# A second rounded copy of layer 1's rows in PSUM, one product bank for both layers, and layer 0's last products in the first tile

## What was changed

In layer 1 the rounded rows are written a second time, into bank 5, and VectorE subtracts that copy instead of the one in SBUF; ScalarE writes a copy only after VectorE has read the one before. Bank 5 was layer 1's second product bank, so all product parts of layer 1, except the last pair's behind the loop, now use bank 4. In layer 0 the last round of the loop is written out by itself: its four product parts stand after chunks 9, 12, 15 and 18 of the first tile, in place of one there and three in the second tile, and ScalarE's and VectorE's order follows. Layer 1's last round is written out too, in the same order as the others.

```diff
+    LAST_PRODUCT_AT = ({9: 0, 12: 1, 15: 2, 18: 3}, {}) if layer == 0 else PRODUCT_AT
...
-        high_ps = [m.bank(5), m.bank(7)]
-        AHEAD = 2 if layer == 0 else 0
-        assert SPLIT % 2 == 0
-        PRODUCT_BANKS = 1 if layer == 0 else 2
+        high_ps = [m.bank(5), m.bank(7)] if layer == 0 else [m.bank(5)]
+        AHEAD = len(high_ps)
+        assert SPLIT % AHEAD == 0
...
-            return m.bank(4 if b % 2 == 0 or layer == 0 and not last else 0 if layer == 0 else 5)
+            return m.bank(4 if b % 2 == 0 or not last else 0)
...
-                        high = high_ps[k % 2] if layer == 0 else rows_hi[:, k, :].bitcast(F32)
-                        nc.vector.tensor_tensor(rows_lo[:, k, :], of_chunk(dve, first, SPLIT_AT[k]), high, ALU.subtract
-                                                ).then_inc(split_lo, 1)
+                        nc.vector.tensor_tensor(rows_lo[:, k, :], of_chunk(dve, first, SPLIT_AT[k]), high_ps[k % AHEAD],
+                                                ALU.subtract).then_inc(split_lo, 1)
...
+                            if last:
+                                low_rows(v, 1, second, 0, 4)
+                                statistics(v, pair, 0, 4)
+                                low_rows(v, 1, second, 4, 6)
+                                read_sums(v, tiles(i, 0), 0)
...
+                        if layer == 0 and last:
+                            low_rows(v, 1, second, 6, SPLIT)
+                            low_rows(v + 1, 0, following, 0, EARLY)
+                            statistics(v, pair, 4, KM).then_inc(stats_done, 1)
...
-                    pe.wait_ge(product_out, HALVES * job + b + (1 if layer == 1 or b == 0 or not final else 0))
+                    pe.wait_ge(product_out, HALVES * job + b + (1 if b == 0 or not final else 0))
...
+                with pe.Fori(0, z.PAIRS - 1) as i:
+                    scatter_pair(i, PRODUCT_AT)
+                scatter_pair(z.PAIRS - 1, LAST_PRODUCT_AT)
...
-                nc.scalar.sem_inc(product_out, PRODUCT_BANKS)
+                nc.scalar.sem_inc(product_out, 1)
...
-                        if layer == 0:
-
-                            act.wait_ge(split_lo, SPLIT * (2 * v + h) + k + 1)
+
+                        act.wait_ge(split_lo, SPLIT * (2 * v + h) + k + 1)
                         act.wait_ge(landed, begin + (SPLIT_AT[k] + 1))
-                        high = nc.scalar.activation(rows_hi[:, k, :], of_chunk(act, first, SPLIT_AT[k]), ACT.Copy)
-                        if layer == 0:
-                            high = nc.scalar.activation(high_ps[k % 2].bitcast(F32R), of_chunk(act, first, SPLIT_AT[k]),
-                                                        ACT.Copy)
-                        high.then_inc(split_hi, 1)
+                        nc.scalar.activation(rows_hi[:, k, :], of_chunk(act, first, SPLIT_AT[k]), ACT.Copy)
+                        nc.scalar.activation(high_ps[k % AHEAD].bitcast(F32R), of_chunk(act, first, SPLIT_AT[k]), ACT.Copy
+                                             ).then_inc(split_hi, 1)
...
+                    act.wait_ge(weights_lo, 1)
+
...
+                        if layer == 0 and last:
+                            high_rows(begin, v, 0, first, 6, SPLIT)
+                            high_rows(begin1, v, 1, second, 0, 2)
+                            read_product(v, pair, 0)
+                            high_rows(begin1, v, 1, second, 2, 4)
+                            load_own(v, tiles(i, 1), 1)
+                            read_product(v, pair, 1)
+                            read_product(v, pair, 2)
+                            high_rows(begin1, v, 1, second, 4, 6)
+                            read_product(v, pair, 3)
+                            high_rows(begin1, v, 1, second, 6, SPLIT)
...
+                        if layer == 0 and last:
+                            high_rows(following_begin, v + 1, 0, following, 0, EARLY)
```

More of the change, by code:

```diff
@@ L561, in _ @@
                     nc.sync.sem_inc(ended, 1)
-                    sp.wait_ge(split_lo, 2 * SPLIT * z.PAIRS * groups + EARLY)
+                    sp.wait_ge(split_lo, 2 * SPLIT * z.PAIRS * groups + EARLY + AHEAD)
                     nc.sync.sem_inc(ended, 1)
@@ L617, in _ @@
                 nc.vector.sem_inc(stats_done, 1)
-                if layer == 0:
-                    nc.vector.sem_inc(split_lo, AHEAD)
+                nc.vector.sem_inc(split_lo, AHEAD)
                 if layer == 0:
@@ L720, in _, with pair_rows @@
                 low_rows(0, 0, dve.snap(first0, min_val=0, max_val=z.CHUNKS - WINDOW + 1), 0, EARLY)
-                with dve.Fori(0, z.PAIRS) as i:
+                def pair_rows(i, last):
                     with dve.Fori(0, groups) as g:
@@ L733, in _ @@
                             selection(v, 1, tiles(i, 1), second)
-                            low_rows(v, 1, second, 0, 3)
-                            read_sums(v, tiles(i, 0), 0)
-                            low_rows(v, 1, second, 3, 5)
+                            if last:
[3 more added lines that the diff above has]
+                                read_sums(v, tiles(i, 0), 0)
+                            else:
+                                low_rows(v, 1, second, 0, 3)
+                                read_sums(v, tiles(i, 0), 0)
+                                low_rows(v, 1, second, 3, 5)
                         else:
@@ L745, in _ @@
                         selection(v + 1, 0, tiles(next_pair, 0), following)
-                        if layer == 0:
+                        if layer == 0 and last:
+                            low_rows(v, 1, second, 6, SPLIT)
+                            low_rows(v + 1, 0, following, 0, EARLY)
+                            statistics(v, pair, 4, KM).then_inc(stats_done, 1)
+                        elif layer == 0:
                             statistics(v, pair, 0, 2)
@@ L759, in _ @@
                         dve.reg_mov(before, i)
+                with dve.Fori(0, z.PAIRS - 1) as i:
+                    pair_rows(i, False)
+                pair_rows(z.PAIRS - 1, True)
                 uses = dve.snap(groups * z.PAIRS)
@@ L791, in clear, with scatter @@
                                      skip_group_check=True)
-                def scatter(i, v, g, tile, h, between):
+                def scatter(i, v, g, tile, h, between, product_at):
                     tile_use = pe.snap(2 * v + h)
@@ L824, in scatter @@
                                 whole.then_inc(used, 1)
-                        if n + 1 in PRODUCT_AT[h]:
-                            product(v, PRODUCT_AT[h][n + 1])
+                        if n + 1 in product_at[h]:
+                            product(v, product_at[h][n + 1])
                 def turn(job, bank=None):
@@ L868, in _, with scatter_pair @@
                 cleared = pe.alloc_register(f"pe_cleared{layer}")
-                with pe.Fori(0, z.PAIRS) as i:
+                def scatter_pair(i, product_at):
                     pe.wait_ge(sums_done[0], i * groups + 1)
@@ L874, in _ @@
                         v = of_use(pe, i, groups, g)
-                        scatter(i, v, g, tiles(i, 0), 0, lambda: turn(v, pe.snap(cleared, min_val=1, max_val=2)))
-                        scatter(i, v, g, tiles(i, 1), 1, lambda: None)
+                        scatter(i, v, g, tiles(i, 0), 0, lambda: turn(v, pe.snap(cleared, min_val=1, max_val=2)), product_at)
+                        scatter(i, v, g, tiles(i, 1), 1, lambda: None, product_at)
                         pe.reg_mov(cleared, 2)
+                with pe.Fori(0, z.PAIRS - 1) as i:
+                    scatter_pair(i, PRODUCT_AT)
+                scatter_pair(z.PAIRS - 1, LAST_PRODUCT_AT)
                 uses = pe.snap(groups * z.PAIRS)
@@ L962, in _, with pair_rows @@
                 high_rows(act.snap(begin0, min_val=0, max_val=MOST), 0, 0, act.snap(first0, min_val=0, max_val=MOST), 0, EARLY)
-                with act.Fori(0, z.PAIRS) as i:
+                def pair_rows(i, last):
                     with act.Fori(0, groups) as g:
@@ L1002, in _ @@
                         act.reg_mov(before, i)
+                with act.Fori(0, z.PAIRS - 1) as i:
+                    pair_rows(i, False)
+                pair_rows(z.PAIRS - 1, True)
                 uses = act.snap(groups * z.PAIRS)
```

## The program it belongs to

```python
# layer 0
agg = jax.ops.segment_sum(x[src], dst, num_segments=N)
h = (1.0 + eps) * x + agg
h = jax.nn.relu(batch_norm(h @ W1 + b1, g1, be1))      # 512 -> 1024
h = h @ W2 + b2                                        # 1024 -> 512
h = jax.nn.relu(batch_norm(h, g2, be2))
x = _layernorm(x + (x + h), axis=-1)
# layer 1
agg = jax.ops.segment_sum(x[src], dst, num_segments=n)
h = jnp.where(indeg[:, None] > 0, agg, x)
h = jax.nn.relu(jnp.einsum('nd,od->no', h, W) + b)     # 512 -> 512
h = (h - mean) * jax.lax.rsqrt(var + BN_EPS) * gamma + beta
x = _layernorm(x + h, axis=-1)
```

## Where the time went without the edit

| What | Value |
|---|---|
| Time, median of 3 runs (lowest to highest) | 2992.05 us (2989.13 to 2992.22) |
| Profiled execution: its time | 3007.25 us |
| Profiled execution: its span, mean granted TensorE clock | 3005.5 us, 0.896 |
| TensorE busy over the span | 2416.7 us, 80% |
| GpSimd / VectorE / ScalarE busy | 51% / 46% / 32% |
| From 1800 to 2850 us (layer 1's gather): TensorE's idle time ahead of a product for VectorE's rest of the sums | 79.8 us |
| The same stretch: GpSimd's idle time ahead of a gather for TensorE | 108.5 us |

### Its profile

One profiled execution on the slowest core, in us unless ns is written; L12 is line 12 of the kernel. 1 busy time (PEld: TensorE's weight loads), 2 busy tenths in 40 slices (PEclk: granted clock), 3 DMA queues, 4 the chain that ended last, 5 costly groups with the idle time before them and its releaser, 6 DMA issues. The chain is left out here.

```text
span 3005.5 us, 42544 instructions
## 1 busy us (share of the span) xinstructions
PE 2416.7 (80%) x9657; PEld 1605.7 (53%) x9658; DVE 1368.5 (46%) x2159; ACT 952.1 (32%) x1674; POOL 1545.7 (51%) x1729
## 2 busy tenths in 40 slices
PE   4888787888888787879997497878888788787875
PEld 2656555555555555568886354444444444454445
DVE  4444444444444444443336544444444444454448
ACT  2444344444444344455555311010101011011116
POOL 6555656555655565500001466666665665666633
PEclk9899899889998899889998698999898898898986
DMA  7666656666666666532235766666666666666668
GB/s 243 176 201 187 206 172 213 183 196 186 205 184 198 185 205 192 177 102 91 91 95 154 250 191 176 187 181 176 177 188 173 187 185 177 191 177 184 177 175 263
DMA packets 180572, 545.11 MB, mean 181 GB/s; under 512 B 48788, under 2 KB 51179, under 8 KB 175795
## 3 DMA queue, kind: packets, MB, share of 16 engines
q0 software_dynamic: 125120, 410.09, 47.3%
q1 hardware_dynamic: 33880, 78.23, 8.9%
q10 hardware_dynamic: 21544, 56.48, 5.6%
HBM read 493.06 MB, written 51.62 MB: 181 GB/s over the span
## 5 line engine op out<-in xcount | busy, mean ns | idle before, releaser
L821 PE MATMUL psum<-ring,select 128*125 x2600 | 1272.9, 618 | 29.3 <-issue 26.0
L571 POOL DMA_INDIRECT ring<-x_in,staged x782 | 741.0, 948 | 517.9 <-issue 213.3
L571 POOL DMA_INDIRECT ring<-x_d,staged x782 | 749.9, 959 | 457.0 <-issue 220.3
L821 PEld LDWEIGHTS psum<-ring,select 128*125 128x125 f32 x2600 | 493.6, 196 | 441.5 <-issue 398.0
L854 PE MATMUL psum<-sumsT_hi,w_hi 128*128 128x250 f32 x1248 | 429.3, 344 | 248.4 <-ACTq L940 115.7
L670 DVE TENSOR_TENSOR rows_lo<-ring,psum 128x512 fp32r<-128x512 f32 x404 | 274.5, 685 | 385.2 <-ACT psum L922 286.0
L854 PEld LDWEIGHTS psum<-sumsT_hi,w_hi 128*128 128x128 f32 x1248 | 271.7, 218 | 317.8 <-ACTq L940 140.9
L920 ACT ACTIVATE rows_hi<-ring 128x512 fp32r x506 | 314.1, 626 | 281.9 <-issue 195.5
L854 PE MATMUL psum<-sumsT_lo,w_hi 128*128 128x250 f32 x1248 | 382.3, 306 | 5.9 <-issue 5.9
L854 PE MATMUL psum<-sumsT_hi,w_lo 128*128 128x250 f32 x1248 | 380.4, 305 | 6.2 <-issue 6.0
L806 PE MATMUL psum<-rows_hi,select_r 128*125 128x512 f32 x500 | 364.0, 728 | 12.7 <-issue 11.6
(11 more groups left out here) (178 smaller groups left out, 2446.1 us busy)
## 6 DMA issues: line engine op xcount, KB each, us to landing
hidden_d<-of_layer ACTq DMA_DIRECT2D x25, 1000.0 KB
act_f<-hidden_d SPq DMA_DIRECT2D x24, 1000.0 KB
ring<-x_in,staged POOLq DMA_INDIRECT x782
ring<-x_d,staged POOLq DMA_INDIRECT x782
own<-x_in ACTq DMA_DIRECT2D x50, 224.0 KB
own<-x_d ACTq DMA_DIRECT2D x50, 224.0 KB
rows_r<-x_in SPq DMA_DIRECT2D x6, 1120.0 KB
x_d<-rows_r SPq DMA_DIRECT2D x6, 1120.0 KB
```

Source lines behind the costliest of these rows:

```text
L571: nc.gpsimd.indirect_dma_start(slot(s), None, table, bass.IndirectOffsetOnAxis(ap=staged[:, s:s + 1], axis=0)).then_inc(gathered[s], 16)
L821: whole = nc.tensor.matmul(agg(h), select[h][:, WHOLE_AT.index(p), :], of_chunk(pe, first, place), start=False, stop=n + 1 == WINDOW, skip ...
```

## Timing with the edit

About level: a run takes 0.32% more time than it did.

The changed kernel is slower: 3004.22 us (median of 42 runs, 2991.56 to 3018.81) against 2993.94 us before (42 runs, 2982.7 to 3011.39), a ratio of 1.0032 with a 95% interval of 1.0021 to 1.0042, so some 10 us. Single executions spread over about 28 us in both kernels. The two profiled ones happen to stand the other way round (span 2999.7 us after, 3005.5 us before), so a difference of whole spans between two traces says nothing here; what the traces can show is which waits are there and which are not.

What follows compares the result with a forecast made beforehand. TensorE was taken as close to full in both places. A 3 us gain in layer 1, nothing for the single bank and an even last pair of layer 0 stood behind the forecast of 2989 us, range 2974 to 3004.

Steps and rivals of the forecast that it cites:

- the margin holds and the bank costs nothing: Layer 1, single product bank: ScalarE's read ends 4.5 us before the second product part begins, so TensorE never waits.
- ScalarE's extra rounding: Layer 1: writing the second copy puts some 1.2 us for two rows ahead of ScalarE's read, within the margin.
- The strongest way to the other side: ScalarE, held by store or VectorE's turn, stalls TensorE half a microsecond in each of 25 pairs: 3002 us; slower 0.24.
- The gain in layer 1: Shorter gathers beside VectorE's difference save some 9 us of GpSimd; a third, 3 us, counts by ending TensorE's waits.
- The last pair of layer 0: Earlier rounding of next weights saves about 1 us, against a first read that may wait for the store: even.

## Looking back

### Why the prediction was wrong

The measured time is 3004.22 us, 10 us and 0.32% above the kernel before; 2989 us was forecast, in a range up to 3004, with no change the likeliest outcome.

**The main cause is layer 1's single product bank.** Given to the kernel before by itself, with no other edit, one bank instead of two made it 0.53% slower (interval 0.31% to 0.74%; medians 3004.62 against 2991.78 us). The second write of the rounded rows by itself, with two product banks kept, made it 0.24% faster (0.06% to 0.42%; 2986.65 against 2991.78 us). Together that is +0.29%. The two as the change has them in layer 1, with layer 0 left as it was, measured +0.34% (0.22% to 0.46%; 3001.53 us), and the whole change +0.32%.

**The step that failed is "the margin holds and the bank costs nothing".** The product of a pair of tiles is made in two parts. With one bank TensorE may begin the second part only when ScalarE has read the first. The forecast took one pair, in which that read was over 4.5 us before the second part began, for all 25. In the same trace, of the kernel before, the second part began ahead of the end of that read in 5 pairs, by up to 4.1 us. Each such pair is free with two banks and a stall with one. In the kernels with one bank and the second part in its old place, the second part starts within 0.3 us behind the read in 9 to 13 of the 25 pairs (in 4 in the kernel before, in none with the second write and two banks). TensorE's wait for the count of banks read, which layer 1 did not have, is there: 7.3 us in the profiled execution of the changed kernel, 23.9 us in that of layer 1's part alone. The margin has to be read over all rounds of a loop: a mean or a typical round hides the ones that stall.

**What makes the read late is TensorE's report, not ScalarE's own work.** The forecast priced the bank by ScalarE's extra rounding, 1.2 us ahead of the read, and a turn of VectorE. In the 11 pairs of the changed kernel in which the second part follows within 0.3 us, ScalarE had been idle for 5.3 to 10.7 us when it began the read. With the read moved ahead of the rounding altogether as many pairs or more stand so close, 13, and nothing came back: the time was 1.006 of the kernel before (part of that belongs to the move itself, which made TensorE wait longer for VectorE's sums). The read starts when the first part is reported done. In one of these pairs the report came at 2831.93, 9.5 us after the recorded end of the part's last matmul, and the next four reports of TensorE came with it, within 0.25 us. The kernel before has such late reports too: one at 2552.72 for a part that ended by its record at 2543.07. In the pair from which the forecast took its margin the report came 1.0 us after the recorded end (2210.26 and 2209.26), while over the 25 pairs of that trace the read began 4.8 us behind that end in the median and 10.6 us at most; so the pair was one of the early ones. Why the reports come so late was not found. With the second part six chunks later in the same single bank, no second part starts within 0.6 us of the read and the time is 0.9949 of the kernel before. That fits the wait, though the move gains more than the wait, and TensorE's mean granted clock was 0.908 there against 0.894.

**The strongest way to the other side had the time and the place, not the holder.** It named 3002 us, by half a microsecond of TensorE's waiting in each of 25 pairs, and it held ScalarE by layer 0's store to DRAM or by VectorE's turn through the one bank that holds the copy. That turn is still there in the kernel with the second write and two product banks, which is faster than before; so the turn costs nothing that outweighs the gain of the copy. That the 3002 us lie close to the measured time is luck.

**The gain in layer 1 was right in kind, and 3 us lies within what was measured.** A third of some 9 us of GpSimd was forecast, 3 us. A gather went from 959 to 945 ns, 11 us of GpSimd in 782 of them, and the second write by itself gained 5.1 us by the medians (2991.78 less 2986.65), 2 to 13 us by its interval. That the shorter gathers make up this gain fits, but was not tested by itself. The Trainium skill's page "SBUF — State Buffer" says under "SBUF: two separate sides" that VectorE and GpSimd share a pair of ports, which a VectorE operation with two inputs in SBUF and a GpSimd operation that reads SBUF hold one at a time, each for its whole length. The gather reads its row numbers from SBUF. The trace agrees: 1.38 us for the gather beside the difference of two SBUF operands, 0.95 us beside that with one operand in PSUM.

**The last pair of layer 0 was counted as even; this is not settled.** In the traces its first read waits for TensorE, not for the store, and the rounding of the next weights ends before the last sums are there, so that it no longer delays them, as forecast; from the first rounding of its sums to the start of the last read it is 53.0 us before and 50.8 us after. Yet this part timed by itself was 0.2% slower (0.06% to 0.35%), while the whole change is no slower than layer 1's part by itself. What costs those 0.2% was not found; the rounds written out by themselves are not ruled out.

### What to carry to other kernels

Before a second buffer is given away for another use, take the distance between the reader's end and the writer's start for every round of the loop, not for one (here one round showed 4.5 us of room, and 5 of 25 had none): rounds in which the writer already starts ahead of the reader's end are stalls to come. A wait that a spare buffer hides stands in no list of waits, because nobody waits. When only one buffer is to be had, the distance in the program between its two uses can be bought by moving the second use later, which cost no instruction here; what it gains has to be timed, since the move shifts other waits too.

### What the runs showed of the hardware that was not expected

TensorE's reports can come long after the recorded ends of the matmuls that make them, and then several at once. In the changed kernel the report of a product part came 9.5 us after the recorded end of its last matmul, with the next four reports within 0.25 us of it (2831.93 to 2832.18), although the chunks that they report end by their records 1.7 to 1.9 us apart. The same holds in the kernel before (9.7 us; the next four at 2552.78 to 2552.97) and in the kernel with the second write and two banks (12.4 us; the next four at 2491.49 to 2491.68). ScalarE was idle meanwhile, 11.43 and 10.60 us in these two, and the order of its program did not change it.

In the kernel with the second write and two banks some matmuls in the middle of a part also stand more than a microsecond apart, with no semaphore named, as its timeline shows:

```profile
2488.62 0.28 PE L870 MATMUL psum<-sumsT_lo,w_hi 128*128 128x250 f32 x1 [1.37 <-issue]
...
2490.02 0.28 PE L870 MATMUL psum<-sumsT_hi,w_lo 128*128 128x250 f32 x1 [1.12 <-issue]
```

Whether the two belong together is open. Matmul ends are modelled, so their records alone don't say when a part was really done; the times of the reports, and of the engines that start on them, do say when it counted as done.
